# Four 8-bit tile buffers and a new order of work in the slots of a fused mixer and ternary FFN

### Which function is being tuned?

```
xn = layernorm(x)                        # x: (4, 4096, 1024)
# mixer: q,k,v = silu(xn W^T); f = log_sigmoid(xn Wf^T)/8; s = 1 - exp(f)
# S1 = S1*exp(f) + k (x) s ;  ok = q . S1 ;  p = softmax(ok)
# S2 = S2*exp(f) + s (x) v ;  o = silu(p . S2)
# mixer = rmsnorm(o) * g_w @ Wo^T
# FFN: weights quantized to -1,0,1 (scale = mean |w|), activations to 8 bits
# ffn = bitlinear(silu(bitlinear(xn, w_gate)) * bitlinear(xn, w_up), w_down)
out = x + mixer + ffn
```

### What does the change do?

The 8-bit tile buffers grow from two to four once the first phase is over; the room comes from keeping one copy of the softplus tile `b_sp` instead of two. In a slot, the sums of squares of the RMS norm (`gram`) move from the start of the next slot to the end of the chunk's own; the first half of the output projection moves from behind the softmax to behind the scores (`AT_`); and the first softmax rows (`qt_dv(c, 0)`) are written before the second maximum. In the FFN the last block's quantized activations get a buffer of their own, and the down projection of the block before it runs after them.

```diff
         b_e = [bt("b_e%d" % i, 512, F32) for i in range(2)]
-        b_sp = [bt("b_sp%d" % i, 1024, F32R) for i in range(2)]
+        b_sp = bt("b_sp", 1024, F32R)
+        stB23 = [bt("stB%d" % i, 1024, FP8) for i in (2, 3)]
+        bc[0] += 2048
...
-        stB = [at("stB%d" % i, 1024, FP8, ST0 + 16384 + i * 1024) for i in range(2)]
+        stB = [at("stB%d" % i, 1024, FP8, ST0 + 16384 + i * 1024) for i in range(2)] + stB23
...
-        qT = at("qT", 4096, BF16, X0 + 45056)
+        qTs = [at("qT", 4096, BF16, X0 + 45056), at("qTl", 4096, BF16, W0)]
...
         def quant_b(m, j, k, t):
             b = k % 4
-            q = bgn["q"] % 2
+            nb = 4 if own_on else 2
+            q = bgn["q"] % nb
...
+        own_on.append(A2_done)
+        stB_tok[2] = stB_tok[3] = A2_done
...
         def ok_dv(c, g):
+            ok_mul(c, g)
+            ok_max(c, g)
+
+        def ok_mul(c, g):
             d = B[c]
...
             bk.put(t)
+            d["okm%d" % g] = t
+
+        def ok_max(c, g):
...
-                t = dmaT("q%d" % i, v3(qT[:, q], 8), v3(qb[:, q], 8), t, V.get("qT"))
+                t = dmaT("q%d" % i, v3(qTs[b == NO - 1][:, q], 8), v3(qb[:, q], 8), t,
+                         gu_end if b == NO - 1 else V.get("qT"))
...
             F_(f, 0)
             AT_(c)
             if w is not None:
-                gram(w)
+                Wo_pe(w, 0)
             bg_b()
             F_(f, 1)
+            if w is not None:
+                Wo_el(w, 0)
             bg_a()
             ok_pe(c, 0)
             ok_dv(c, 0)
             ok_ex(c, 0)
             ok_pe(c, 1)
-            ok_dv(c, 1)
+            ok_mul(c, 1)
+            qt_dv(c, 0)
+            ok_max(c, 1)
             up(c, 0)
             ok_ex(c, 1)
-            qt_dv(c, 0)
-            if w is not None:
-                Wo_pe(w, 0)
-                Wo_el(w, 0)
             up(c, 1)
...
             K_(f, 1)
+            gram(c)
             bg_a()
             bg_b()
             Q_(f, 0)
...
         AT_(c)
-        gram(w)
         ok_pe(c, 0)
...
                 if sl == 3:
...
-                    down(b - 1)
+                    if b < NO - 1:
+                        down(b - 1)
...
+                if sl == 0:
+                    gu_end = ("pe", pe.n)
             if b < NO:
                 gu_quant(b)
+            if b >= NO - 1:
+                down(b - 1)
```

More of the change, by code:

```diff
@@ L138, in build_nc @@
         slots = {}
-        for n in (["x0", "x1", "t0", "t1", "st0", "st1", "st2", "st3", "qs0", "qs1",
+        for n in (["x0", "x1", "t0", "t1", "st0", "st1", "st2", "st3", "qs0", "qs1", "qs2", "qs3",
                    "a0", "a1", "o0", "o1", "o2", "o3", "y0", "y1", "q0", "q1", "q2", "q3", "wd", "gw"]
@@ L372, in build_nc @@
         stg_tok = [None] * 4
-        stB_tok = [None] * 2
+        stB_tok = [None] * 4
         wsc_t = {}
@@ L468, in build_nc @@
         clips = []
+        own_on = []
         def bg_a(n=1):
@@ L742, in F_ @@
             bk.put(t)
-            s = c % 2
-            d["sp%d" % h] = act(b_sp[s][:, hsl(h)], b_e[h], AF.Ln, t,
-                                U.get(("sp", s, h)), U.get(("spp", s)), bias=1.0)
+            d["sp%d" % h] = act(b_sp[:, hsl(h)], b_e[h], AF.Ln, t,
+                                U.get(("sp", h)), U.get("spp"), bias=1.0)
         def GS_pe(c, h):
             d = B[c]
-            s = c % 2
-            spv = b_sp[s][:, hsl(h)]
+            spv = b_sp[:, hsl(h)]
             g = RP.take()
@@ L764, in dc_pe @@
             for j in range(8):
-                p = mm(m.ap[:, 2 * j:2 * j + 2], b_sp[s][:, j * 128:(j + 1) * 128], ones2,
+                p = mm(m.ap[:, 2 * j:2 * j + 2], b_sp[:, j * 128:(j + 1) * 128], ones2,
                        True, True, m.freed, c2, d["sp0"], d["sp1"], mark=(j == 7))
             d["pm"] = p
-            U[("spp", s)] = p
+            U["spp"] = p
         def dc_el(c):
@@ L783, in GS_el @@
             s = c % 2
-            e1 = act(b_e[h], b_sp[s][:, hsl(h)], AF.Exp, d["sp%d" % h], scale=-0.125)
-            U[("sp", s, h)] = e1
+            e1 = act(b_e[h], b_sp[:, hsl(h)], AF.Exp, d["sp%d" % h], scale=-0.125)
+            U[("sp", h)] = e1
             g = d["g%d" % h]
@@ L904, in ok_dv @@
             bk.put(t)
+            d["okm%d" % g] = t
+        def ok_max(c, g):
+            d = B[c]
+            okv = b_ok[:, hsl(g)]
             nm = nmax[:, 2 * g:2 * g + 2]
             t = dv(lambda e: e.tensor_reduce(out=nm, in_=v3(okv, 2), axis=AXX,
-                                             op=ALU.max, negate=True), t,
+                                             op=ALU.max, negate=True), d["okm%d" % g],
                    U.get(("nm", g)))
@@ L1193, in down @@
             s = b % 2
+            qT = qTs[b == NO - 1]
             bk = [RD.take(), RD.take()]
```

### What did one profiled run look like?

One profiled execution on the slowest core, in us unless ns is written; L12 is line 12 of the kernel. 1 busy time (PEld: TensorE's weight loads), 2 busy tenths in 40 slices (PEclk: granted clock), 3 DMA queues, 4 the chain that ended last, 5 costly groups with the idle time before them and its releaser, 6 DMA issues.

```text
span 1579.6 us, 24175 instructions; the slowest of 8 cores (1563.3 to 1579.6 us)
## 1 busy us (share of the span) xinstructions
PE 1379.6 (87%) x7996; PEld 707.2 (45%) x7996; DVE 861.4 (55%) x1475; ACT 655.6 (42%) x1082; POOL 191.3 (12%) x225
## 2 busy tenths in 40 slices
PE   3677999787789887778878699999999999999997
PEld 1233444354445554445545444444444444444443
DVE  2455556356665666666676444555554555555542
ACT  2564322467678876767775231111111111111111
POOL 1000000011111111112112111111101111110110
PEclk9898999889999999988999999999999999999999
DMA  8997999526666556676662763223223333333312
GB/s 155 213 213 168 247 260 289 134 59 194 182 203 209 177 157 184 184 183 184 190 185 84 242 191 73 70 56 70 65 69 74 74 74 74 74 74 74 65 43 47
DMA packets 193691, 219.70 MB, mean 139 GB/s; under 512 B 125856, under 2 KB 146336, under 8 KB 192416
## 3 DMA queue, kind: packets, MB, share of 16 engines
q1 hardware_dynamic: 187664, 197.18, 47.9%
q0 software_dynamic: 5904, 20.97, 5.7%
HBM read 167.78 MB, written 29.36 MB: 125 GB/s over the span
## 4 chain that ended last, share of the span: by engine, by line
PE 57%; DMA 19%; DVE 12%; issue 7%; ACT 3%; SPq 2%; DVEq 0%; POOL 0%; ACTq 0%; POOLq 0%
PE ps L263 56%; DMA gu_s<-stB 7%; DMA wd_s<-stB 3%; DMA xin<-xp 3%; DMA stg<-wgT 3%; DVE STf L297 2%; DMA stg<-wuT 1%; DVE stB L458 1%; DMA wf<-wfT 1%; DVE b_w L297 1%; PE ps L268 1%; DMA xin<-xr 1%; SPq L308 1%; DVE b_qt L297 1%; SPq L304 1%
## 5 line engine op out<-in xcount | busy, mean ns | idle before, releaser
L263 PE MATMUL ps<-wgu,xnTb 128*128 128x512 fp8e4 x2048 | 447.7, 380 | 0.2 <-DMA wgu<-gu_s 0.2
L263 PEld LDWEIGHTS ps<-wgu,xnTb 128*128 128x128 bf16 x2048 | 200.8, 98 | 242.7 <-issue 3.4
L280 ACT ACTIVATE sg<-ps,ccol 128x512 f32<-128x512 f32 x128 | 86.1, 685 | 437.9 <-PE ps L263 436.7
L263 PE MATMUL ps<-wd,qT 128*128 128x512 fp8e4 x1024 | 225.0, 381 | 8.3 <-DMA qT<-qb 8.3
L283 DVE TENSOR_TENSOR gu<-ps,sg 128x512 f32<-128x512 f32 x128 | 88.4, 691 | 190.8 <-PE ps L263 179.3
L263 PEld LDWEIGHTS ps<-wd,qT 128*128 128x128 bf16 x1024 | 100.4, 98 | 130.5 <-issue 10.7
L458 DVE TENSOR_SCALAR stB<-stg 128x1024 fp8e4<-128x1024 f32 x96 | 67.1, 699 | 136.6 <-DMA gu_s<-stB 71.5
L280 ACT ACTIVATE stg<-stg,wsc 128x1024 f32<-128x1024 f32 x96 | 109.6, 1143 | 41.3 <-DMA stg<-wuT 17.0
L416 DVE TENSOR_REDUCE part<-stg 128x1 f32<-128x1024 f32 x64 | 77.7, 1218 | 50.5 <-DMA stg<-wgT 24.9
L263 PE MATMUL ps<-wf,xnTa 128*128 128x512 bf16 x256 | 69.9, 436 | 36.4 <-DMA wf<-wfT 25.5
L301 POOL CAST b_s<-STf 128x512 bf16<-128x512 f32 x64 | 42.7, 670 | 476.3 <-DVE STf L297 440.8
(11 more groups left out here) (137 smaller groups left out, 1963.3 us busy)
## 6 DMA issues: line engine op xcount, KB each, us to landing
stg<-wgT SPq DMA_DIRECT2D x64, 512.0 KB, 5.7
stg<-wuT SPq DMA_DIRECT2D x64, 512.0 KB, 5.7
stg<-wdT SPq DMA_DIRECT2D x64, 512.0 KB, 4.7
xin<-xr SPq DMA_DIRECT2D x32, 512.0 KB, 4.4
xin<-xp SPq DMA_DIRECT2D x16, 512.0 KB, 6.2
gu_s<-stB SPq DMA_DIRECT2D x64, 128.0 KB, 5.1
at_s<-b_wo SPq DMA_DIRECT2D x32, 256.0 KB, 2.1
wgu<-gu_s POOLq DMA_DIRECT2D x8, 1024.0 KB, 18.3
```

The source lines that it names most:

```text
L263: return pe(lambda e: e.matmul(out=out, lhsT=lhsT, rhs=rhs, start=start, stop=stop, skip_group_check=True), *toks, mark=mark)
L280: return sc(lambda e: e.activation(out=out, in_=in_, func=func, **kw), *toks)
```

### How long did it take before?

| | |
|---|---|
| median of 3 runs | 1584.09 us (1582.63 to 1586.8) |
| profiled execution | 1581.18 us; span of its slowest core 1579.6 us |
| busy, share of the span | TensorE 87%, VectorE 55%, ScalarE 42%, GpSimd 12% |
| chain that ended last | TensorE 57%, DMA 19%, VectorE 12%, issue 7%, ScalarE 3% |
| of it, stores of 8-bit tiles | gu_s<-stB 7%, wd_s<-stB 3% |
| mean granted clock by core | 0.957 to 0.964 |

### What happened to the run time?

Change in run time: -1.5%.

The kernel after takes 1560.74 us (median of 4 runs, 1559.48 to 1561.89) against 1584.56 us: a ratio of 0.9849, 95% interval 0.9832 to 0.9866, 24 us less. The spans of its cores are 1534.3 to 1560.4 us. In some executions the cores of one die or of both show a lower granted clock and take longer; all times and traces in this document are of the other executions, if nothing else is said.

A forecast was written before the change was run, and what follows sets the result against it. The prediction took the ring of two 8-bit tile buffers, freed only when stores land, to bound the quantizing slots. Its terms summed as 1584 - 38 + 9 - 8 = 1547 us, range 1526 to 1571 us.

The forecast's parts named there:

- The ring of two buffers bounds the quantizing slots: four buffers, minus 38 us.: Slots making 8-bit tiles: buffers wait for stores; four save 3.5 to 4 us in each of about ten slots.
- The busier DMA: Slots with four buffers: DMA some 0.8 busy at 34 us a slot, up from 0.68, and slower for it.
- The staging loads are the next limit.: Ring of four staging buffers in quantizing slots: load, scaling and clip allow about 2 us a tile.
- The strongest rival: Slots: loads pace tiles, the ring gives nothing, table loads cost 2.5 us in all fifteen: 1614 us; chance of slower 0.05.
- Two more table loads a slot: plus 9 us.: ScalarE, moved norm sums: two more table loads of 1.28 us a slot, charged 0.6 us over fifteen slots.
- Projection and softmax rows moved: zero.: Slots: half projection fills TensorE's mask wait but stops hiding the softmax; earlier rows repay about half; net zero.
- At the end minus 8 us.: FFN end: the last but one down projection fills TensorE's 8.3 us wait for the last transposes, minus 8 us.

### Why was the prediction right in direction and range and too hopeful in size?

The forecast was 37 us faster, 1547 us (1526 to 1571); measured were 24 us, 1560.7 us. The main cause of the gain is the ring of four 8-bit tile buffers, worth about 41 us with nothing else changed; the main cause of its smallness is the new order of work in the slots, the output projection and the softmax rows moved, which cost 36 to 39 us and gave most of it back.

- **"The ring of two buffers bounds the quantizing slots: four buffers, minus 38 us."** Right. VectorE's waits for stores went from 103.4 to 5.9 us. With only the buffers changed (plain copies for the transposing transfers in both kernels) the ratio to the original fell from 0.9894 to 0.9633, some 41 us, and the fifteen slots by the mean of eight cores from 534.9 to 491.5 us. That the size came out so near is partly luck. The 38 us were ten slots at 3.8 us, less than half of an excess of 9 us over a summing slot; but that excess was read from one of the longest slots, 40.41 us, where the mean excess of the ten slots was 6.2 us (5.6 with plain copies), and the buffers took 4.2 us of it away, more than half. The busier DMA that was to hold the gain down showed a share of 0.67, not 0.8, in a slot of 32.38 us.
- **"The staging loads are the next limit."** The strongest rival, and false here. Loads landed in 6.5 us instead of 5.7, but with four buffers alone a quantizing slot was by the mean 1.4 us longer than a summing one (31.46 us), and ScalarE waited less for loads than before, 11.4 us for 25.2 on core 3.
- **"Two more table loads a slot: plus 9 us."** Wrong, it is nothing that can be told from the noise. The kernel has 30 more loads of 1283 ns, and without them it took 1550.7 us for 1551.0 (plain copies in both; the 95% intervals are 3 us to either side); ScalarE would be idle where they stand, waiting for TensorE's projections (3.1 us in a summing slot without the loads, 1.0 us with them). I priced a busy time (27.04 of 31.46 us) and did not look at the idle gaps in the slot. The Trainium skill, page "ScalarE: Activation LUTs", section "What ACT_TABLE_LOAD costs", gives 1283 ns for a load, which the trace has to the nanosecond; the further 1380 ns of drain that it adds do not show, since in the timeline of the kernel after ScalarE's instruction before a load ends at 498.96 us, the load begins at 498.98 us and the logarithm at 500.27 us.
- **"Projection and softmax rows moved: zero."** This is the step that failed: it is plus 36 us by the medians, plus 39 by the ratios (0.9797 less 0.9550, of 1584 us). With both moves undone and all else of the change kept, in kernels with plain copies, the kernel took 1514.9 us for 1551.0, and a summing slot 31.66 us for 34.35. I weighed only what TensorE has to fill its waits with, and not what the moves do to the two engines that answer it. Half a projection in front of the forget gate's second product and the scores makes both later, 4.11 us behind the mask (`b_at`) for 2.83. The rows in front of the second maximum make VectorE wait for ScalarE's first exponentials before it can find that maximum, and ScalarE then waits 1.94 us for the maximum with the exponentials of the gates behind it (31.9 us over the slots of a core, 3.7 with both moves undone): the exponential of the second head pair started 3.5 us later in the slot. Each move alone hides the other's cost: rows put back alone gave 12 to 18 us, the projection put back alone 3 to 4 us, because TensorE's wait for the rows (3.2 us, then 1.8) was replaced by one of 2.0 us for the one PSUM bank that both halves use and that ScalarE's copy of the first had to free.
- **What the half projection was good for was gone.** In the kernel before, TensorE waited 37.5 us in all for the mask, which stands behind the clip on VectorE. Four buffers alone end that (33.4 to 0.5 us with plain copies). That the half projection would have paid with two buffers is not shown; with four it had nothing left to fill there.
- **"At the end minus 8 us."** Right: the wait of 8.3 us for the last transposes is gone from the trace of the kernel after and nothing came in its place. With plain copies the stretch from the last slot to the end took by the mean of eight cores 701.3 us with the buffers alone and 692.9 us with all of the change but the two moves.

The parts add up. With plain copies, by the mean of eight cores of one execution each, the buffers take 43 us from the fifteen slots, the norm sums in the chunk's own slot add 1, the two moves 37, and the end takes 8: minus 13 us, where the ratios of the whole change give minus 15 (0.9894 to 0.9797). With the transposing transfers the change gave 24 us; there the slots of the kernel before are 7 us longer than with copies and those of the kernel after 2 us, which is 5 of the 9 us between.

What stays open: the sizes of the parts are measured with plain copies, where the kernel before is 17 us faster than with transposes (0.9894) and the change is worth 1.0% and not 1.5%. That many slots of the kernel after are the same with copies and with transposes (34.35 and 35.28 us) speaks for the same costs there. Why the transposes cost the slots of the kernel with two buffers more (7 us for 2) was not tried.

### What carries over to other kernels?

When a ring of buffers is too short, read how long its slot lasts (here a store, 5.1 us) against how often it is needed, and lengthen the ring before anything is reordered around the wait; then look again at whether the wait that the reordering was to fill is still there. Before an instruction is moved on an in-order engine, write down what stands behind it on the engine that gives its input and on the one that takes its output: a result made earlier that waits for another engine makes everything behind it later. Undo two moves together as well as one by one: here they gave 12 to 18 and 3 to 4 us alone and 36 together. A busy share of 86% says nothing of what an added instruction costs; the idle gaps of that stretch do.

### What did the runs show of the hardware?

- 30 more loads of ScalarE's tables, 38 us of busy time in the idle time of ScalarE, changed the time by 0.3 us (1550.7 to 1551.0).
- With plain copies of the same bytes in place of the 112 transposing transfers the kernel before ran at 0.9894 (0.9865 to 0.9923) of its time, though in slots and FFN TensorE waited for a transpose only once, 8.3 us, and waited 7.4 us there for the copy. The kernel after ran 0.5% faster with copies (0.9849 and 0.9797). By the mean of eight cores the first phase was 6.5 us shorter in both kernels, the fifteen slots 7 us in the kernel before and 2 us in the kernel after.
- The mean granted clock of a slot was 1.00 in one and 0.95 in the next in the same kernel. At 0.95 TensorE was busy 1.3 us more and waited that much less, 34.34 us for 34.35: in these slots, which TensorE doesn't bound, its clock cost nothing.
